# Layer 0 of a two-layer graph kernel: another order of the engines' lists, sum steps from turn 24 on, and identity transposes ahead of the waits for gathered rows

### What does this kernel compute?

```python
def reference(x, src, dst, edge_type_32, edge_weight, ...):
    def _L0_gnn_ref(x, src, dst, edge_weight, Wk, bk, Wq, bq, Wv, bv, rel_att, rel_msg):
        k = (x @ Wk.T + bk).reshape(N, H, dk)        # N 50000, H 8, dk 16
        q = (x @ Wq.T + bq).reshape(N, H, dk)
        v = (x @ Wv.T + bv).reshape(N, H, dk)
        qp = edge_weight[:, None, None] * rel_att[None]
        att = ((q[dst] + qp) * k[src]).sum(-1) * inv_sqrt_dk     # 25000 edges, dst sorted
        val = jnp.einsum('ehd,hdk->ehk', v[src], rel_msg)
        m = jax.ops.segment_max(att, dst, num_segments=N)
        e = jnp.exp(att - m[dst])
        s = jax.ops.segment_sum(e, dst, num_segments=N)
        w = e / s[dst]
        h = jax.ops.segment_sum(w[..., None] * val, dst, num_segments=N)
        return jax.nn.relu(h.reshape(N, D))
    ...
    x = _layernorm(x + _L0_gnn_ref(x, src, dst, edge_weight, ...), axis=-1)
    x = _layernorm(x + _L1_gnn_ref(x, deg_isqrt[:, None], src, dst, edge_type_32, ...), axis=-1)
    return x
```

### What does the change do?

All in layer 0. The sum steps begin at turn 24 instead of 8, so 13 instead of 21 of them lie in the turns. TensorE projects keys and values before queries, runs a step's small products before its transposes, and makes eight transposes of the identity into a free key buffer ahead of each wait for gathered rows (two a turn). There are four key buffers and one query buffer instead of three and two. GpSimd waits for each half of its buffer apart. The zeroing of layer 1's table moves from the drain into the turns, and the exchange of partial sums across partitions from turn 49 to turn 69. The fetch from the table of sums stands 5 turns before the end of the scatters instead of 9. ScalarE's and VectorE's lists get a matching order.

```diff
--- before.py
+++ after.py
@@ -33,17 +33,19 @@
 PIECE_FROM = [0] + PIECE_ENDS[:-1]
 PIECE_W = [G * n for n in PIECES]
 W = max(PIECE_W)
-KV = 3
+KV = 4
 XS = 3
 LEAD = 3
-FIRST_STEP = PIECES[0] + 1
+FIRST_STEP = 24
 OPENING = 3
 BEHIND = 5
 STEP_EVERY = 2
 EARLY_STEPS = (NG - FIRST_STEP) // STEP_EVERY + 1
 DRAIN = 4
+FILL = 8
 SMALL_STEPS = NG + 2
-FETCH_AT = NG - 9
+FETCH_AT = NG - 5
+ACROSS_AT = NG + 20
 TINY = 1e-30
 NONE = 1e30
 FAR = 3.0e38
@@ -611,13 +613,13 @@
         ps_t = [c.enter_context(nc.psum_tensor(f"ps_t{b}_f", [P, G * P], F32)) for b in range(2)]
         ps_qkv = c.enter_context(nc.psum_tensor("ps_qkv_f", [P, 10, 2, P], F32))
         ps_s = c.enter_context(nc.psum_tensor("ps_s_f", [P, 512], F32))
-        ps_q = [ps_qkv[:, 2 * s:2 * s + 2, :, :].rearrange("p k c n -> p (k c) n") for s in range(2)]
-        ps_kv = [ps_qkv[:, 4 + 2 * b:6 + 2 * b, :, :].rearrange("p k c n -> p k (c n)") for b in range(KV)]
+        ps_q = ps_qkv[:, 0:2, :, :].rearrange("p k c n -> p (k c) n")
+        ps_kv = [ps_qkv[:, 2 + 2 * b:4 + 2 * b, :, :].rearrange("p k c n -> p k (c n)") for b in range(KV)]
         tmp = xin[:, :, :, :].rearrange("p s j d -> p (s j d)")[:, 0:(HEADS + 1) * 2 * P]\
             .rearrange("p (h n) -> p h n", h=HEADS + 1)
 
-        src_in, dst_in, saved, q_done, q_used = (sems(n) for n in (
-            "src_in", "dst_in", "saved", "q_done", "q_used"))
+        src_in, dst_in, saved = (sems(n) for n in ("src_in", "dst_in", "saved"))
+        q_done, q_used = sem("q_done"), sem("q_used")
         kv_done, v_copied, k_used = (sems(n, KV) for n in ("kv_done", "v_copied", "k_used"))
         t_full, t_free = sems("t_full"), sems("t_free")
         x_in, x_out = sems("x_in", XS), sems("x_out", XS)
@@ -645,11 +647,11 @@
         def _(pool):
             for i in range(NG):
                 s, u = i % 2, i // 2
-                if u > 0:
-                    pool.wait_ge(t_full[0], ends_before(i - 2, 0) + 1)
-                    pool.wait_ge(t_full[1], ends_before(i - 2, 1) + 1)
-                    pool.wait_ge(saved[s], 16 * u)
                 for e, landed in enumerate((src_in, dst_in)):
+                    if u > 0:
+                        pool.wait_ge(t_full[e], ends_before(i - 2, e) + 1)
+                    if u > 0 and e == 1:
+                        pool.wait_ge(saved[s], 16 * u)
                     for j in range(G):
                         nc.gpsimd.indirect_dma_start(
                             out=ends[:, s, e, j, :], out_offset=None, in_=m["x"][:, :],
@@ -711,22 +713,21 @@
                     .then_inc(s_cleared, 16)
 
             for i in range(LAST_TURN + 4):
-                for d in range(2 * (i - NG), min(2 * (i - NG) + 2, NG)) if i >= NG else ():
-                    clear(d)
                 k, done, long_done = STEP_AT.get(i - 2), STEP_AT.get(i - 3), STEP_AT.get(i - 4)
+                if i < NG:
+                    s, u = i % 2, i // 2
+                    sp.wait_ge(dst_in[s], 64 * (u + 1))
+                    sp.dma_start(m["xd_kept"][0][:, G * i:G * i + G, :], ends[:, s, 1, :, :]).then_inc(saved[s], 16)
+                    clear(i)
+                    if i == NG - 1:
+                        for s in range(2):
+                            sp.wait_ge(saved[s], 16 * len(range(s, NG, 2)))
                 if XS + i < NG:
                     load_x(XS + i)
                 if STEP_AT.get(i) == 0:
                     load_end(0)
                 if k is not None and within(k + 1) is not None:
                     load_end(k + 1)
-                if i < NG:
-                    s, u = i % 2, i // 2
-                    sp.wait_ge(dst_in[s], 64 * (u + 1))
-                    sp.dma_start(m["xd_kept"][0][:, G * i:G * i + G, :], ends[:, s, 1, :, :]).then_inc(saved[s], 16)
-                    if i == NG - 1:
-                        for s in range(2):
-                            sp.wait_ge(saved[s], 16 * len(range(s, NG, 2)))
                 if done is not None and within(done) is not None:
                     keep(done)
                 if long_done is not None and within(long_done - 2) is not None:
@@ -742,9 +743,18 @@
         def _(pe):
             mm = nc.tensor.matmul
 
+            def keep_busy(i):
+                b, n = 2 * i % KV, 2 * i // KV
+                if n > 0:
+                    pe.wait_ge(k_used[b], n)
+                for k in range(FILL):
+                    nc.tensor.transpose(ps_kv[b][:, 0, (k % 2) * P:(k % 2 + 1) * P], ident[:, :], ident[:, :])
+
             def turn_ends(i):
                 s, u = i % 2, i // 2
                 for e, landed in enumerate((src_in, dst_in)):
+                    if i > 0:
+                        keep_busy(i - 1)
                     pe.wait_ge(landed[s], 64 * (u + 1))
                     if ends_before(i, e) > 0:
                         pe.wait_ge(t_free[e], ends_before(i, e))
@@ -753,17 +763,8 @@
                     last.then_inc(t_full[e], 1)
 
             def project(i):
-                s, u = i % 2, i // 2
-                for e in range(2):
-                    pe.wait_ge(t_free[e], ends_before(i, e) + 1)
-                if u > 0:
-                    pe.wait_ge(q_used[s], u)
-                mm(ps_q[s], m["ones3"][:, :], m["bq_parts"][:, :].unsqueeze(1).to_broadcast([3, G, D]),
-                   start=True, stop=False, skip_group_check=True)
-                for j in range(G):
-                    last = mm(ps_q[s][:, j, :], ends_t[:, s, 1, j * P:(j + 1) * P], m["wq_sb"][:, :], start=False,
-                              stop=True, skip_group_check=True)
-                last.then_inc(q_done[s], 1)
+                s = i % 2
+                pe.wait_ge(t_free[0], ends_before(i, 0) + 1)
                 for h in range(2):
                     b, n = (2 * i + h) % KV, (2 * i + h) // KV
                     if n > 0:
@@ -775,6 +776,15 @@
                         last = mm(ps_kv[b][:, j, :], ends_t[:, s, 0, a:a + P], m["wkv_sb"][:, :], start=False,
                                   stop=True, skip_group_check=True)
                     last.then_inc(kv_done[b], 1)
+                pe.wait_ge(t_free[1], ends_before(i, 1) + 1)
+                if i > 0:
+                    pe.wait_ge(q_used, i)
+                mm(ps_q, m["ones3"][:, :], m["bq_parts"][:, :].unsqueeze(1).to_broadcast([3, G, D]),
+                   start=True, stop=False, skip_group_check=True)
+                for j in range(G):
+                    last = mm(ps_q[:, j, :], ends_t[:, s, 1, j * P:(j + 1) * P], m["wq_sb"][:, :], start=False,
+                              stop=True, skip_group_check=True)
+                last.then_inc(q_done, 1)
 
             def turn_sums(g, n, used):
                 pe.wait_ge(normed, g + 1)
@@ -792,13 +802,6 @@
 
             def sum_step(i, k):
                 t, p, pp, ppp = (within(k - n) for n in range(4))
-                if t is not None:
-                    pe.wait_ge(hot_ready, t + 1)
-                    pe.wait_ge(t_free[1], hots_before(t))
-                    nc.tensor.transpose(ps_t[1][:, 0:P], hot[:, t % 2, :, :].rearrange("p j r -> p (j r)"),
-                                        ident[:, :]).then_inc(t_full[1], 1)
-                if pp is not None:
-                    turn_sums(pp, G, sums_before(pp))
                 if k >= 2:
                     pe.wait_ge(small_read, k - 1)
                 if p is not None:
@@ -809,6 +812,13 @@
                     last = logits(ppp, G)
                 if k >= 1:
                     last.then_inc(small_full, 1)
+                if t is not None:
+                    pe.wait_ge(hot_ready, t + 1)
+                    pe.wait_ge(t_free[1], hots_before(t))
+                    nc.tensor.transpose(ps_t[1][:, 0:P], hot[:, t % 2, :, :].rearrange("p j r -> p (j r)"),
+                                        ident[:, :]).then_inc(t_full[1], 1)
+                if pp is not None:
+                    turn_sums(pp, G, sums_before(pp))
 
             def gather_parts(n, h):
                 pe.wait_ge(s_mine, n + 1)
@@ -826,7 +836,7 @@
                     project(i)
                 if STEP_AT.get(i - 1) is not None and STEP_AT[i - 1] <= SMALL_STEPS:
                     sum_step(i, STEP_AT[i - 1])
-                if i == NG:
+                if i == ACROSS_AT:
                     gather_parts(0, HEADS)
                     gather_parts(1, HEADS + 1)
             pe.wait_ge(s_scaled, 1)
@@ -841,9 +851,11 @@
                 s, u = i % 2, i // 2
                 for e in range(2):
                     act.wait_ge(t_full[e], ends_before(i, e) + 1)
-                    if i >= 2:
+                    if i >= 2 and e == 0:
                         last = 2 * (i - 2) + 1
                         act.wait_ge(kv_done[last % KV], last // KV + 1)
+                    elif i >= 2:
+                        act.wait_ge(q_done, i - 1)
                     nc.scalar.activation(ends_t[:, s, e, :], ps_t[e][:, :], ACT.Copy).then_inc(t_free[e], 1)
 
```

(59 more changed lines are left out.)

### What does the profiler show before the change?

How to read it: one execution, slowest core, us unless ns; L and a number is a source line. 1 busy time by engine, 2 the same in 40 slices (tenths; PEclk the granted TensorE clock), 3 DMA queues, 4 the chain that set the end, 5 groups by cost and what they waited for, 6 DMA issues and landing times. The chain is left out here.

```text
span 1882.1 us, 25669 instructions
## 1 busy us (share of the span) xinstructions
PE 1365.9 (73%) x6353; PEld 976.6 (52%) x6353; DVE 1340.8 (71%) x5582; ACT 841.5 (45%) x2251; POOL 1112.8 (59%) x1198
## 2 busy tenths in 40 slices
PE   0767576767775526544299999999999957888873
PEld 0444354545554425444166666666666645666662
DVE  6466767666766787653278788787878857888884
ACT  2455555545564214432033333333333314777774
POOL 3777565656564677655644666666667534444550
PEclk9877666667766655555599999999999977787785
DMA  3556554555453539972234444444444416777872
GB/s 121 195 186 204 175 191 159 194 167 186 167 190 123 151 119 317 318 238 99 67 80 119 130 127 127 127 121 127 122 128 131 120 69 234 267 262 262 262 260 88
DMA packets 215594, 316.54 MB, mean 168 GB/s; under 512 B 27002, under 2 KB 131782, under 8 KB 215472
## 3 DMA queue, kind: packets, MB, share of 16 engines
q1 hardware_dynamic: 169496, 207.29, 34.8%
q0 software_dynamic: 31488, 56.69, 11.3%
q10 hardware_dynamic: 14488, 51.22, 6.8%
HBM read 168.82 MB, written 154.13 MB: 172 GB/s over the span
## 5 line engine op out<-in xcount | busy, mean ns | idle before, releaser
L654 POOL DMA_INDIRECT gathered_f<-in_x,gather_idx x392 | 377.4, 963 | 224.1 <-issue 183.0
L1375 PE MATMUL ps_p_g<-bases_sb_g,gathered_t_g 128*128 128x512 f32 x784 | 373.8, 597 | 1.7 <-DVE odd_g L1604 1.3
L1604 DVE SCALAR_TENSOR_TENSOR even_g<-ps_p_g,coef,even_g 128x128 f32<-128x128 f32 x588 | 202.8, 345 | 106.0 <-ACT odd_g L1456 105.6
L1288 POOL DMA_INDIRECT delta_table<-rows,scatter_idx x197 | 198.3, 1007 | 121.6 <-DVE rows L1599 67.5
L1303 POOL DMA_INDIRECT gathered_g<-x_table,gather_idx x196 | 188.3, 961 | 118.4 <-PE ps_t_g L1358 60.4
L663 POOL DMA_INDIRECT x_table<-rows,scatter_idx x197 | 202.2, 1026 | 77.2 <-issue 64.6
L1981 POOL TENSOR_TENSOR rows<-rows,a_all_o 128x256 f32<-128x256 f32 x196 | 142.2, 757 | 178.2 <-DMA rows<-delta_table 154.8
L1455 ACT ACTIVATE even_g<-ps_p_g,coef 128x128 f32<-128x128 f32 x196 | 72.0, 367 | 322.4 <-PE ps_p_g L1375 301.2
L1604 DVE SCALAR_TENSOR_TENSOR odd_g<-ps_p_g,coef,odd_g 128x128 f32<-128x128 f32 x588 | 201.1, 342 | 0.0
L1375 PEld LDWEIGHTS ps_p_g<-bases_sb_g,gathered_t_g 128*128 128x128 f32 x784 | 133.1, 191 | 99.7 <-issue 86.6
L1379 PEld LDWEIGHTS ps_g_g<-xg_g 128*128 128x128 f32 (+1 forms) x784 | 118.4, 191 | 94.3 <-issue 93.7
(11 more groups left out here) (351 smaller groups left out, 2930.1 us busy)
## 6 DMA issues: line engine op xcount, KB each, us to landing
sums_table<-rows SPq DMA_DIRECT2D x98, 256.0 KB, 4.7
xin_f<-in_x SPq DMA_DIRECT2D x48, 512.0 KB, 3.9
x_table<-xin_f ACTq DMA_DIRECT2D x48, 512.0 KB
delta_table<-rows SPq DMA_DIRECT2D x48, 512.0 KB
xg_g<-x_table SPq DMA_DIRECT2D x48, 512.0 KB, 5.2
rows<-x_table SPq DMA_DIRECT2D x48, 512.0 KB, 4.2
rows<-delta_table SPq DMA_DIRECT2D x48, 512.0 KB, 6.1
out<-rows ACTq DMA_DIRECT2D x48, 512.0 KB, 6.6
```

Source lines behind the costliest of these rows:

```text
L654: nc.gpsimd.indirect_dma_start(out=ends[:, s, e, j, :], out_offset=None, in_=m["x"][:, :], in_offset=bass.IndirectOffsetOnAxis(ap=gather_i ...
L1288: nc.gpsimd.indirect_dma_start(out=m["delta_table"][:, :], out_offset=bass.IndirectOffsetOnAxis(ap=scatter_idx[:, col:col + 1], axis=0), i ...
L1375: mm(ps_p[:, j % 2, half, :, :], ends_t[:, i % 2, j * P:(j + 1) * P], bases_sb[:, half * 512:(half + 1) * 512], start=True, stop=True).the ...
L1604: return stt(out, ps_p[:, j % 2, b // 4, b % 4, :], coef[:, t, b:b + 1], out, ALU.mult, ALU.add)
```

### How long did it take before?

| | before |
|---|---|
| time, median of 3 | 1881.91 us (1874.99 to 1884.36) |
| profiled execution | 1883.84 us, span 1882.1 us |
| TensorE busy | 1365.9 us (73%), mean granted clock 0.785 |
| VectorE busy | 1340.8 us (71%) |
| ScalarE busy | 841.5 us (45%) |
| GpSimd busy | 1112.8 us (59%) |
| DMA | 316.54 MB, mean 168 GB/s |

### What happened to the run time?

The edit saved 2.6% of the run time.

The changed kernel took 1830.38 us (median of four, 1826.67 to 1837.49), the kernel before 1881.7 us (here a median of four; the table ahead has three of them): ratio 0.9737, 95% interval 0.9698 to 0.9776, 51 us less. The mean granted clock rose from 0.785 to 0.827, TensorE's busy time from 1366 to 1407 us.

The account below looks back on a forecast made before the run. The prediction took GpSimd to bound layer 0's turns of gathers while nothing blocks it. Saving 62 us in the gathers plus 2 us in the drain, with layer 1 untouched, gave 1818 us, range 1775 to 1865.

Parts of the forecast that it names:

- At a good clock a turn nears 10 us, so the gathers end 62 us earlier: Layer 0's turns of gathers: nearly 10 us a turn, last gather at 542 instead of near 604 us, 62 us saved.
- Eight more steps in the drain cost 48 us: Layer 0's drain: eight more sum steps, at 6 us a step, cost 48 us.
- With the DMA engines free a drain step nears the 5.2 us of its four scatters, 25 us: Layer 0's drain: zeroing moved into the turns frees DMA, 38 steps can near 5.2 us each, about 25 us taken back.
- 21 instead of 36 scatters behind the fetch from the table of sums, 20 us: End of layer 0's drain: fewer scatters of 1.3 us follow the fetch, whose 24.8 us wait costs less, 20 us taken back.
- The exchange of partial sums no longer stands ahead of the first drain step, 5 us, an estimate: Start of layer 0's drain: the exchange across partitions no longer precedes the first step, an estimated 5 us taken back.
- 2 us from the drain: Layer 0's drain as a whole: 48 us of added steps against the amounts taken back, staying near 305 us, 2 us less.

### Why was the prediction right, and where its parts were not?

The forecast was 1818 us, within 1775 to 1865; 1830 us was measured. The direction and the net size held; two of the mechanisms behind them did not, and their errors partly cancelled, so the closeness of the sum is in part luck.

**The main cause.** The gain comes from two parts of the change together. Starting the sum steps at turn 24 removes eight of them from the turns of gathers, each worth about 4 to 5 us of GpSimd's time. The changes to the drain, that is to the steps and scatters behind the last gather, keep the same eight from costing as much there: GpSimd's 197 scatters set its end, and no longer the steps. The late start by itself gains nothing: the kernel before with it alone took 1881.6 us, gathers 42.5 us shorter, the scatters' part 44.5 us longer. The other changes by themselves gain little: the changed kernel with the sum steps from turn 8 again took 1870.7 us, since of 28 us won in the scatters' part 15 went into a longer wait ahead of it and 4 into the gathers. Both together took 1830.4 us.

**At a good clock a turn nears 10 us, so the gathers end 62 us earlier: the step that failed.** The saving was 33 us in the profile after, and the clock was not its cause. A turn took 11.0 us on average (392 gathers from 30.4 to 571.2 us), the very top of the 10 to 11 us forecast. The added transposes raised the granted clock of the stretch from 47 to 282 us from 0.79 to 0.91 of 2.4 GHz, but GpSimd set the pace there with 188 instructions, and 189 without them. Without them the last gather ended at 569.9 us, with them at 571.2. In the turns that do have a sum step, the pair still took 24 us, as before, against 20 us of gathers, and with the early start put back the gaps were the old ones or longer (9.6, 4.6, 4.3 and 7.1 us, against 9.6, 4.7, 2.2 and 7.2). I had read the slow clock and the slow turns of one stretch as cause and effect. The sum step delays the turn by itself: TensorE stands still in it, 3.2 us at 384 us, until ScalarE has normalised the rows, and is late for the transposes that free GpSimd's buffer. The Trainium skill's page "Perfetto Trace Analysis", section "Optimization Strategies", gives as the general goal to keep the matmul engine as highly utilised as possible, and where it is idle, to optimise the engines that block the critical path. The first half, taken as a goal in itself, is not borne out by this case's runs: the added transposes filled TensorE without a stage of layer 0 getting measurably shorter.

**Eight more steps in the drain cost 48 us: right.** With the late start alone the scatters' part grew by 44.5 us.

**With the DMA engines free a drain step nears the 5.2 us of its four scatters, 25 us: right in sign, too small, and for the wrong reason.** (From the 6 us a step of the forecast, 38 steps give 30 us, not 25.) The step fell from 5.6 us at best to 4.0. With the old order inside the step and free DMA engines it was 5.6 us again, and the kernel took 1851.5 us, 21 us more than the changed one. It is the order, small products ahead of the transposes, that cuts a ring through TensorE, VectorE and ScalarE. The move of the zeroing matters as well: back in the drain, it stretched the steps to 6.7 us for a while and the kernel took 1845.1 us, 15 us more. The two losses are not to be added: both act through steps that come too late for GpSimd.

**21 instead of 36 scatters behind the fetch from the table of sums, 20 us: not needed in the end.** (It was 37 before.) With 4.0 us steps the last sums were written out at 799.6 us and landed 3.6 us later at most, while GpSimd would have reached the old place of the fetch at 814.4 us; at the new one it waited 0.3 us. In a drain that the steps bound it does matter: with the old order inside the step, where the fetch waited 9.9 us, 28.2 us followed it, against 48.8 us in the kernel before with the late start alone. The kernel took 1851.5 us there, still 30 us less than the latter; the moved zeroing and exchange are in that difference too. No run moved the fetch alone. The forecast also counted shorter steps (25 us) and this (20 us) side by side, though both act on the same wait.

**The exchange of partial sums no longer stands ahead of the first drain step, 5 us, an estimate: not tested.** The two steps around the exchange took 27.0 and 18.3 us in the kernel before, and 23.8 and 19.1 us at its new place, so it costs the chain of steps nearly as much as ever. With the late start alone GpSimd waited 18.4 us for it at 656 us; in the changed kernel the profile shows no such wait. No run moved it alone.

**Not in the forecast: a new wait.** GpSimd waits for the last chunk of normalised node rows before it scatters, 26.6 us instead of 12.0, since the new lists of ScalarE and VectorE handle a chunk late in its turn: its write was issued 0.2 us before the last gather ended in the kernel before (604.4 against 604.6 us), and 14.2 us after it (585.4 against 571.2) in the changed one. With the chunks a turn further ahead the wait was 18.9 us and the time 1814.0 us, of which the shorter wait explains 7.7 us. So the change gave back up to 15 us here.

The sum, then: 62 us from the gathers and 2 us from the drain were forecast; the profile shows 33 us from the gathers, 29 too few, and 13 us from the drain, 11 too many (28 us won in the scatters' part, 15 us lost in the new wait), 46 us together. The medians differ by 51 us; the profiled execution of the changed kernel was its slowest.

**What stays open.** Whether the added transposes give nothing or up to 10 us, why the last gather of the changed kernel ended at 571 us when three of its variants had 562 to 566 us (each was profiled once), and what the places of the fetch and of the exchange are worth by themselves.

### What carries over to other kernels?

Where one engine's queue sets the pace in two stages, moving work from the first to the second pays only if the second has room; look for the wait that ends last in both before and after the move. Judge a higher clock or a busier TensorE by the queue that paces the stage: count its instructions per window, and if that number does not move, nothing was gained in that stage. In a step that passes through several engines, put what an engine can do at once ahead of what it must wait for; here, with the DMA engines half idle in both, that alone took the step from 5.6 to 4.0 us.

### What did the hardware show that I had not expected?

The write of the last chunk, 424 KB from 106 partitions, was issued at 604.4 us in the kernel before and released GpSimd at 616.6, 12 us; the writes of the full chunks, 512 KB from 128 partitions, have a median of 3.7 us to landing in the changed kernel. The window of the changed kernel from 587 to 590 us, with that write under way:

```profile
587.00:590.00 3.00, 0.00 (x0) 0.00 (x0) 2.93 (x12) 0.11 (x1) 0.00 (x0) 0.70 0.14 53
```

The DMA engines' share is 0.14, close to two of sixteen, at 53 GB/s. The window from 578 to 581 us looks the same; there the last chunk of the zeroing, also 424 KB and issued at 573.9 us, was on its way:

```profile
578.00:581.00 3.00, 3.00 (x28) 3.00 (x29) 1.90 (x7) 1.25 (x4) 0.00 (x0) 1.00 0.14 44
```

Other transfers were under way in both windows, so neither shows one write by itself. The Trainium skill's page "DMA: Bandwidth & Descriptors", section "Why a DMA increments its semaphore by 16 and not by 1", says that a transfer is spread over the largest number of engines up to 16 that divides the slowest dimension of both its sides. For 106 partitions that would be two, and these windows agree. No run here split that write into a part of 96 partitions and a rest; as it stands right in the wait of 26.6 us, that would be the next thing to try.
